# GpSimd multiplies by cosines where edge spectra were made ahead, and four smaller moves of loads and last tiles

## The diff under test

In the message stage the product by cosines of the 12 tiles whose edge spectrum was made ahead goes from VectorE to GpSimd, where it stands behind the gather of the tile four later and ahead of the fold of the tile three later. VectorE waits for it only ahead of the sum. SyncE issues the message stage's second and third edge loads when TensorE has transposed the first and second tile of gathered rows. The loads of the weights that later stages use go from the end of the first stage to the start of the stage of the node maxima. In the stage of the node maxima and in the last stage, the statistics, variances and scales of the last tiles stand earlier in the lists, and VectorE normalises half of the last tile.

```diff
# message stage, GpSimd
-                unrolled(ET, [(0, gather_nodes), (1, fold_edges)])
+                def products_by_cosines(w):
+                    if not done_ahead(w.t):
+                        return
+                    pool.wait_ge(b_fxc, w.t + 1)
+                    pool.wait_ge(b_z, w.t)
+                    nc.gpsimd.tensor_tensor(out=by_cos[:, :, :], in0=fx[:, w.slot(2), :, :],
+                                            in1=ahead_e[:, w.t // 4, 0:1, :].broadcast_to([P, 2, TILE]),
+                                            op=ALU.mult).then_inc(b_part, 1)
+
+                unrolled(ET, [(0, gather_nodes), (4, products_by_cosines), (1, fold_edges)])
# message stage, SyncE: load_edges
+                        if w.t in (1, 2):
+                            sp.wait_ge(b_xt, w.t)
# message stage, ScalarE: spectrum_x
+                    need(act, b_part, w.t - 1)
# message stage, VectorE: multiply
                     if done_ahead(w.t):
                         need(dve, b_sc, w.t * C)
-                        cosines, sines = ahead_e[:, w.t // 4, 0:1, :], ahead_e[:, w.t // 4, 1, :]
+                        sines = ahead_e[:, w.t // 4, 1, :]
                     else:
                         dve.wait_ge(b_fe, others(w.t) * 2 + 1)
-                        cosines, sines = ps_z[:, 0:1, :], ps_z[:, 1, :]
-                    v.tensor_tensor(out=by_cos[:, :, :], in0=fx[:, s, :, :],
-                                    in1=cosines.broadcast_to([P, 2, TILE]), op=ALU.mult).then_inc(b_part, 1)
-                    if not done_ahead(w.t):
+                        cosines, sines = ps_z[:, 0:1, :].broadcast_to([P, 2, TILE]), ps_z[:, 1, :]
+                        v.tensor_tensor(out=by_cos[:, :, :], in0=fx[:, s, :, :], in1=cosines,
+                                        op=ALU.mult).then_inc(b_part, 1)
                         dve.wait_ge(b_fe, (others(w.t) + 1) * 2)
-                    dve.wait_ge(b_part, w.t + 1)
+                        dve.wait_ge(b_part, w.t + 1)
                     v.tensor_tensor(out=ps_z[:, 0, :], in0=fx[:, s, 1, :], in1=sines, op=ALU.mult)
                     v.scalar_tensor_tensor(out=ps_z[:, 1, :], in0=fx[:, s, 0, :], scalar=sig[:, 0:1],
                                            in1=sines, op0=ALU.mult, op1=ALU.mult).then_inc(b_prod, 1)
                     dve.wait_ge(b_prod, w.t + 1)
+                    if done_ahead(w.t):
+                        dve.wait_ge(b_part, w.t + 1)
                     v.tensor_tensor(out=ps_z[:, :, :], in0=ps_z[:, :, :], in1=by_cos[:, :, :],
                                     op=ALU.add).then_inc(b_z, 1)
# first stage, SyncE: these loads leave it, and stand ahead of load_x in the stage of the node maxima
-                for dest, w in ((wl, w_loop), (wi, w_in), (idft_sb, idft_t)):
-                    sp.dma_start(dest[:, :, :], chunks(w)).then_inc(loaded_w, 16)
-
-                for c in range(C):
-                    win = bass.AP(loop_rel2.tensor, c * P, [[1, P], [1, D]])
-                    sp.dma_start(hankel[:, c, :], win).then_inc(loaded_w, 16)
-                sp.dma_start(dft_sb[:, :, :], dft).then_inc(loaded_w, 16)
-                sp.dma_start(sig[:, :], sigma).then_inc(loaded_w, 16)
-                for dest, v in ((wb_col, w_bias), (gam_col, bn_gamma), (bet_col, bn_beta)):
-                    load_column(sp, dest, v, loaded_w)
# stage of the node maxima: ScalarE, then VectorE
-                    for j in range(J):
+                    for j in range(J // 2 if w.last else J):
...
-                unrolled(NT, [(0, clear), (2, copy_spectrum), (2, copy_xt), (5, root), (6, normalise), (7, store_x1)])
+                unrolled(NT, [(0, clear), (2, copy_spectrum), (2, copy_xt), (5, root_late), (7, store_x1),
+                              (6, normalise), (5, root_last)])
...
-                unrolled(NT, [(1, add_max), (2, variance), (1, relu_add), (3, scales), (1, statistics),
-                              (0, fold_edges)])
+                unrolled(NT, [(1, add_max), (2, variance_late), (1, relu_add), (3, scales_late), (2, scales_second),
+                              (1, statistics), (0, fold_edges), (1, variance_soon), (2, scales_third),
+                              (1, scales_last), (1, normalise_half)])
# last stage: ScalarE, then VectorE
-                    for j in range(J):
+                    for j in range(J // 2 if w.last else J):
...
-                unrolled(NT, [(1, add), (3, shift), (2, statistics), (2, variance)])
+                def normalise_half(w):
+                    if not w.last:
+                        return
+                    dve.wait_ge(r_nb, w.t + 1)
+                    need(dve, r_st[w.slot(4)], w.t // 4 * 16)
+                    for j in range(J // 2, J):
+                        a = v.tensor_scalar(out=yo[:, w.slot(4), j, :], in0=res[:, w.slot(4), j, :],
+                                            scalar1=rs[:, w.slot(2), j:j + 1], scalar2=nb[:, w.slot(2), j:j + 1],
+                                            op0=ALU.mult, op1=ALU.add)
+                    a.then_inc(r_nb, 1)
...
+                unrolled(NT, [(1, add), (3, shift), (2, statistics_late), (2, variance_late), (1, statistics_last),
+                              (1, variance_last), (3, normalise_half)])
```

More of the change, by code:

```diff
@@ L894, in load_x @@
                     sp.dma_start(p1_x[0:n, w.slot(4), :, :], node_rows(x, w.t, w.last)).then_inc(p_x[w.slot(4)], 16)
+                for dest, w in ((wl, w_loop), (wi, w_in), (idft_sb, idft_t)):
+                    sp.dma_start(dest[:, :, :], chunks(w)).then_inc(loaded_w, 16)
+                for c in range(C):
+                    win = bass.AP(loop_rel2.tensor, c * P, [[1, P], [1, D]])
+                    sp.dma_start(hankel[:, c, :], win).then_inc(loaded_w, 16)
+                sp.dma_start(dft_sb[:, :, :], dft).then_inc(loaded_w, 16)
+                sp.dma_start(sig[:, :], sigma).then_inc(loaded_w, 16)
+                for dest, v in ((wb_col, w_bias), (gam_col, bn_gamma), (bet_col, bn_beta)):
+                    load_column(sp, dest, v, loaded_w)
                 with sp.If(sp.value_load(unsorted[0:1, 0:1]) > 0):
@@ L986, in store_x1, with root_late, root_last @@
                     act.wait_ge(p_y, w.t + 1)
+                    if w.last:
+                        act.wait_ge(p_nb, NT + 1)
                     act.dma_start(node_rows(x1, w.t, w.last), yo[0:n, w.slot(4), :, :]).then_inc(p_st[w.slot(4)], 16)
-                unrolled(NT, [(0, clear), (2, copy_spectrum), (2, copy_xt), (5, root), (6, normalise), (7, store_x1)])
+                def root_late(w):
+                    if not w.last:
+                        root(w)
+                def root_last(w):
+                    if w.last:
+                        root(w)
+                unrolled(NT, [(0, clear), (2, copy_spectrum), (2, copy_xt), (5, root_late), (7, store_x1),
+                              (6, normalise), (5, root_last)])
                 all_stored(act, p_st, NT)
@@ L1041, in scales, with variance_late, variance_soon, scales_late @@
                                            in1=rs[0:n, w.slot(2), :], op0=ALU.mult, op1=ALU.mult).then_inc(p_nb, 1)
-                unrolled(NT, [(1, add_max), (2, variance), (1, relu_add), (3, scales), (1, statistics),
-                              (0, fold_edges)])
+                def normalise_half(w):
+                    if not w.last:
+                        return
+                    s = w.slot(2)
+                    dve.wait_ge(p_nb, w.t + 1)
+                    need(dve, p_st[w.slot(4)], w.t // 4 * 16)
+                    for j in range(J // 2, J):
+                        a = v.tensor_scalar(out=yo[0:TP, w.slot(4), j, :], in0=res[0:TP, w.slot(4), j, :],
+                                            scalar1=rs[0:TP, s, j:j + 1], scalar2=nb[0:TP, s, j:j + 1],
+                                            op0=ALU.mult, op1=ALU.add)
+                    a.then_inc(p_nb, 1)
+                def variance_late(w):
+                    if w.t < NT - 2:
+                        variance(w)
+                def variance_soon(w):
+                    if w.t >= NT - 2:
+                        variance(w)
+                def scales_late(w):
+                    if w.t < NT - 3:
+                        scales(w)
+                def scales_third(w):
+                    if w.t == NT - 3:
+                        scales(w)
+                def scales_second(w):
+                    if w.t == NT - 2:
+                        scales(w)
+                def scales_last(w):
+                    if w.t == NT - 1:
+                        scales(w)
+                unrolled(NT, [(1, add_max), (2, variance_late), (1, relu_add), (3, scales_late), (2, scales_second),
+                              (1, statistics), (0, fold_edges), (1, variance_soon), (2, scales_third),
+                              (1, scales_last), (1, normalise_half)])
         p1_mem.close()
@@ L1534, in store @@
```

(27 more changed lines are left out.)

## What the kernel has to compute

```python
def _L0_gnn_ref(x, src, dst, theta_w, theta_b, phi_w, phi_b):
    e = relu((x[dst] - x[src]) @ theta_w.T + theta_b + x[src] @ phi_w.T + phi_b)
    out = jax.ops.segment_max(e, dst, num_segments=x.shape[0])
    return jnp.where(jnp.isfinite(out), out, 0.0)

def ccorr(a, b):
    return irfft(conj(rfft(a)) * rfft(b), n=a.shape[-1])

def _L1_gnn_ref(node_ft, edge_ft, norm, ...):
    loop_msg = ccorr(node_ft, loop_rel) @ w_loop
    msg = ccorr(node_ft[src], edge_ft) @ w_in
    agg = segment_sum(msg, dst) * norm
    h = agg + w_bias + loop_msg
    h = (h - mean(h, 0)) * rsqrt(var(h, 0) + 1e-5) * bn_gamma + bn_beta
    return tanh(h)

x = _layernorm(x + _L0_gnn_ref(...))
x = _layernorm(x + _L1_gnn_ref(...))
```

## The kernel as it stood

| what | us |
|---|---|
| median of 3 executions | 2138.13 |
| lowest, highest | 2137.57, 2139.9 |
| the profiled execution, its own time | 2134.58 |
| its span in the profile | 2132.4 |
| TensorE matmuls busy | 1802.1 (85%) |
| VectorE busy | 1728.2 (81%) |
| GpSimd busy | 1403.5 (66%) |
| ScalarE busy | 1279.2 (60%) |

### Its profile

The page is one execution under the profiler, slowest core; times in us unless marked ns, Lnnn a source line. Parts: engine busy times, 40 slices in busy tenths (PEclk is TensorE's granted clock), DMA queues, the critical chain, the costliest instruction groups (busy, mean ns, idle before and its releaser), DMA issues. The chain is left out here.

```text
span 2132.4 us, 32605 instructions
## 1 busy us (share of the span) xinstructions
PE 1802.1 (85%) x9434; PEld 1382.7 (65%) x9434; DVE 1728.2 (81%) x4114; ACT 1279.2 (60%) x2267; POOL 1403.5 (66%) x1457
## 2 busy tenths in 40 slices
PE   6999988989999994999999969998999986555554
PEld 4788867877777773555555557777777775444443
DVE  7999977887888884899999967666776677888887
ACT  3666647877888783233233324444444447999998
POOL 6777747777777775777777637777777773333333
PEclk9999989999999997999999989999999997555555
DMA  4777768888787774566656547666665655999998
GB/s 130 223 223 224 223 213 252 265 257 244 246 238 236 240 233 149 184 194 203 189 179 207 176 144 238 216 209 209 191 208 186 202 168 183 417 409 409 406 414 326
DMA packets 191516, 504.49 MB, mean 237 GB/s; under 512 B 40080, under 2 KB 64686, under 8 KB 191384
## 3 DMA queue, kind: packets, MB, share of 16 engines
q1 hardware_dynamic: 81548, 226.25, 33.9%
q10 hardware_dynamic: 53388, 189.26, 22.2%
q0 software_dynamic: 56448, 87.51, 15.1%
HBM read 381.11 MB, written 188.48 MB: 267 GB/s over the span
## 5 line engine op out<-in xcount | busy, mean ns | idle before, releaser
L489 POOL DMA_INDIRECT ag<-agg_rows,ptr x392 | 392.7, 1002 | 151.2 <-issue 117.4
L489 POOL DMA_INDIRECT mg<-max_rows,ptr x392 | 393.1, 1003 | 141.6 <-issue 113.8
L928 PE MATMUL p_ps_a<-w_dst,p_xt_sb 128*128 128x256 f32 x1568 | 366.0, 388 | 15.2 <-ACT p_xt_sb L957 14.1
L1350 PE MATMUL q_ps_h<-q_xt,w_h 128*128 128x512 f32 x1176 | 325.0, 412 | 50.1 <-DVE an L1427 50.0
L928 PEld LDWEIGHTS p_ps_a<-w_dst,p_xt_sb 128*128 128x128 f32 x1568 | 295.4, 193 | 69.8 <-issue 17.1
L523 PE MATMUL ps_y<-ident,th 128*128 128x128 f32 (+1 forms) x784 | 190.2, 424 | 150.2 <-ACT th L1518 148.6
L1350 PEld LDWEIGHTS q_ps_h<-q_xt,w_h 128*128 128x128 f32 x1176 | 209.2, 191 | 100.4 <-issue 63.8
L523 PEld LDWEIGHTS ps_y<-ident,th 128*128 128x128 f32 (+1 forms) x784 | 152.0, 221 | 188.1 <-ACT th L1518 187.9
L489 POOL DMA_INDIRECT b_xs_sb<-x,src_cols x196 | 203.1, 1036 | 69.6 <-issue 52.2
L489 POOL DMA_INDIRECT xs<-in_x,src_cols x196 | 199.2, 1016 | 70.6 <-issue 58.1
L1427 DVE TENSOR_SCALAR an<-ag,norm_node 128x256 f32<-128x256 f32 x392 | 120.2, 368 | 135.5 <-DMA ag<-agg_rows,ptr 135.4
(11 more groups left out here) (154 smaller groups left out, 3695.0 us busy)
## 6 DMA issues: line engine op xcount, KB each, us to landing
x_ring<-x SPq DMA_DIRECT2D x191, 512.0 KB, 7.6
p_x<-in_x SPq DMA_DIRECT2D x97, 512.0 KB, 4.8
x<-yo ACTq DMA_DIRECT2D x97, 512.0 KB
out<-r_yo ACTq DMA_DIRECT2D x97, 512.0 KB, 6.7
h_t<-hs ACTq DMA_DIRECT2D x66, 512.0 KB, 3.0
hs<-h_t SPq DMA_DIRECT2D x66, 512.0 KB, 9.2
max_rows<-rows ACTq DMA_DIRECT2D x49, 512.0 KB, 3.4
agg_rows<-b_rows_sb ACTq DMA_DIRECT2D x49, 512.0 KB, 5.2
```

The lines of the kernel that those rows point to most:

```text
L489: nc.gpsimd.indirect_dma_start(out=dest[:, w.slot(4), j, :], out_offset=None, in_=table, in_offset=bass.IndirectOffsetOnAxis(ap=cols[:, w. ...
L928: mm = nc.tensor.matmul(ps_a[0:n, w.slot(2), j, :], xt[:, w.slot(2), c, j * P:j * P + n], w_dst[:, c, :], start=(c == 0), stop=(c == C - 1))
L1350: nc.tensor.matmul(part(ps_h[:, s, :, :], m, n), w_h[kw][:, c, m * P:(m + 1) * P], part(xt[kx][:, s, :, :], c, n), start=(k + c == 0), sto ...
```

## Forecast, written ahead of the run

The prediction took the message stage to be bound by TensorE, nearly always busy, with VectorE close behind. A loss of 43 us less 8 us gained made about 35 us slower: 2172 us, range 2157 to 2188.

## Measured

New time over old: 1.033, so slower.

The changed kernel took 2211.56 us (median of 4, 2202.32 to 2215.34), the kernel before 2138.98 us in the same comparison: a ratio of 1.033, with a 95% interval from 1.0307 to 1.0353. It is 73 us slower; 2172 us was forecast, with a range up to 2188.

The account below looks back on a forecast made before the run.

Parts of the forecast that it names:

- the product comes too late, and the delay isn't caught up: Message stage: product ends near 1012.3, sum starts late; 11 tiles lose 3.5 to 4.5 us each, about 43 us.
- the transform was taken at its old duration: Message stage: TensorE's edge transform, 2.16 us before, delayed by the late scan; GpSimd's round about 4 us longer.
- what the gather waited for: Message stage: gather waits for TensorE's transposes ending at 1003.09, so the product starts near 1009.8.
- The other side of the forecast: Message stage: GpSimd early enough for product at 1007.6; 10 and 8 us won, 2120 us; faster by over 0.2%: chance 0.04.
- The other parts: Moves outside the product by cosines: together give back 8 us.
- the end of the last stage: Last tiles: one of two steps 3.43 us apart goes, and half a 2 us normalisation: about 4 us gained.
- the end of the maxima stage: Last tiles of the stage of the node maxima, reordered: 2 us gained.
- the spaced edge loads: Message stage, second and third edge loads issued after TensorE's transposes: 2 us gained.
- the weight loads: Loads moved from the end of the first stage to the start of the maxima stage: nothing gained.

## Afterwards

### Why the direction was right and the size wrong

**The main cause.** The product by cosines, moved to GpSimd behind the gather of a later tile, ends some 6 us after VectorE needs it, and delays a loop that runs through three engines: sum and scan, edge transform, GpSimd's next fold, its gathers, the next product. A round of four tiles takes 39.5 us, not 32.8 us, and the message stage 507.7 us, not 431.4 us. With this product back on VectorE and every other part of the change kept the kernel took 2125.93 us, 0.9951 of the kernel before, whereas the whole change took 1.033 of it.

**What the loss of about 82 us consists of.** With the product where the change put it and TensorE kept busy by repeated transposes while it waited, the ratio fell from 1.033 to 1.020: about 28 us are TensorE's lower clock behind its waits at ten tiles. With the product ahead of the gather it fell to 1.002: 41 us more are the product's lateness, nearly all of it at full clock. Between that and the kernel with the product on VectorE (0.9951) lie 13 us that this earlier place doesn't take away. The message stage alone, the only one in which these kernels' code differs, took 507.7, 483.3, 442.7 and 431.5 us in the four traces: 24, 41 and 11 us. The other 6 of the 82 us lie in stages whose code is the same and are not explained. Of the 11 us, some 6 come with VectorE's product by sines, which took 2.66 us beside GpSimd's product and 0.69 us without it, and delayed TensorE by 0.7 us a round. Most of the rest comes with the first tiles made ahead: at the first of them VectorE still waited 8.37 us for the product.

**Right: the product comes too late, and the delay isn't caught up.** The forecast had GpSimd finish the product after four gathers, and a round longer by the product and by a wait for the edge transform. The trace shows this order, with a product of 2.35 us, near the 2.5 us estimated. It had a round grow by about 4 us. In the kernel whose TensorE was kept busy in its waits, the round grew from 32.8 to 37.0 us, by 4.2 us.

**Wrong: the transform was taken at its old duration.** This is the step that failed. The forecast added a longer wait to TensorE and went on counting its work at the speed of a TensorE that never waits. After a wait of 6.40 us the granted clock was 0.50, and the edge transform took 3.68 us instead of 2.16 us, inside the loop that sets the round. The round grew by 6.6 us, not 4. With the clock kept up at ten of the twelve tiles the kernel took 2180.31 us, inside the range that was forecast. The Trainium skill, "TensorE: Matmul & The Clock Gate", Part 1, names these two levels, 1.2 and 2.4 GHz, and ties them to how busy the engine has been lately. By that rule the longer wait makes the next matmuls slow, and the trace agrees: 0.50 behind the wait, 1.00 where repeated transposes filled all but 1.2 us of it.

**Wrong as well: what the gather waited for, and so the first tile.** The forecast said that the gather ahead of the product waited for transposes that ended at 1003.09 us, and took from that the earliest possible product. The code has the gather of tile t + 4 wait for the transposes of tile t, which were long done: in the trace of the kernel before it started at 1004.16 us with 0.15 us of idle time behind GpSimd's own folds, which ran from 1001.52 to 1004.01 us. GpSimd simply was that far behind.

This also hid the first tile made ahead. VectorE's product by sines there came 42.8 us behind the start of the stage, not 50.0 us as before, while GpSimd's gather ahead of the product began at 49.6 us, not 49.1 us. So VectorE waited 12.89 us there, and 5.3 to 6.6 us at the ten others. These 7 us were in no term: without the clock's 24 us the message stage lost 52 us, where 43 were forecast.

**Left out: the neighbour.** The other side of the forecast, 2120 us if GpSimd were early enough, counted VectorE's 1.21 us as saved whenever the product was ready. With the product placed early, in the kernel that took 1.002 of the kernel before, the saving was eaten by the product by sines, which ran beside it. The Trainium skill, "GPSIMD Engine Reference", section 8 (Key points), says that GpSimd shares its SBUF interfaces with VectorE and contends with VectorE instructions that have two SBUF inputs; the trace agrees, with 2.66 us against 0.69 us. The same section calls VectorE about twice as fast on elementwise work; the trace agrees, with 2.35 us for this product on GpSimd and 1.21 us on VectorE.

**The other parts were sized well in sum, not in place.** The forecast gave 8 us: 4 for the end of the last stage, 2 for the end of the maxima stage, 2 for the spaced edge loads, nothing for the weight loads. Together they gave 9.7 us. Where they gave it is known only roughly, since these parts were read from traces and not run one by one, and the four kernels that share them differ by several us in stages with the same code. In these four the maxima stage began 3.4 to 5.1 us sooner than before: the weight loads, put at nothing, had been taken out of SyncE's list ahead of it. The message stage began 2.5 to 7.0 us sooner. With the product on VectorE its first sum came 19.5 us behind its start, not 25.2 us (837.32 - 817.83 and 850.05 - 824.87), which is likely the spaced edge loads, yet the stage lasted as long as before: 4 us went again where VectorE's product met two folds of GpSimd and took 3.60 us. The last two stages took from 1.1 us less to 1.7 us more than before; the two steps of the last tiles now stand 1.48 us apart, not 3.43 us, but the forecast gain of 4 us isn't seen in the whole.

### What to carry to other kernels

Before work moves to a less busy engine, find where in that engine's list it would stand and when the list gets there; a share of 66% busy says nothing of that, and a late instruction costs its lateness at every turn if the loop comes back to the same engine. Where a change makes TensorE wait for several microseconds, price the matmuls behind the wait at the lower clock, and once more whatever waits for them. Look also at what the neighbour of the new place does at that moment: where GpSimd and VectorE each read two SBUF operands, VectorE's instruction ended only after GpSimd's here, so that moving one of them saved nothing.

### What the runs showed of the hardware

- A wait of TensorE of 6.4 us in an otherwise busy stage was followed by 5 us at a granted clock of 0.50; with a wait of 1.2 us in the same place it stayed at 1.00. Behind ten such waits (4.6 to 6.4 us) the lower clock cost about 28 us of 2211 us.
- Shorter waits were followed by it too, but not always: behind 2.33 us at the last tile made ahead of the kernel with repeated transposes the clock was 0.53 and the transform took 3.57 us; behind 2.44 us at an earlier tile, where the repeats came before the wait, it took 2.16 us.
- VectorE's 128x512 product of two SBUF operands took 2.66 us beside a GpSimd product of two SBUF operands, and 0.69 us alone. In ten such pairs VectorE's took 2.65 to 3.27 us and GpSimd's kept its 2.35 us; in one more VectorE's had begun 0.06 us sooner and kept its 0.69 us, and GpSimd's took 2.84 us. VectorE's 128x1024 product of two SBUF operands took 3.60 us beside two folds of GpSimd, against 1.22 us; with one operand in PSUM it kept its 1.21 us.
